# Two-layer graph attention: layer-1 mask transposed by DMA, layer 1 two slots later, aggregation two slots behind, DVE takes the layer-1 minimum first

## The chip, the cores and the metric

One core of one Trainium2 chip. Times are device microseconds (us). A change is judged on the median of timed runs; the rows come from one profiled execution of the kernel before.

## What is computed

Eight graphs (B) of 1024 nodes (N) with 128 features (D) and an integer matrix `adj`. Each of two layers normalises x, applies an attention over all 1024 nodes and adds the result to x. Cut to what matters:

```python
h = max(layernorm(x), 0)
# layer 0, rows i over columns j; entries of adj that are not 1..4 get -9e15
scores = leaky(einsum('bid,bjd->bij', h * a_0, h)) where adj == 1     # a_1, a_2, a_3 for adj 2, 3, 4
x = x + softmax(scores, axis=-1) @ h
h = max(layernorm(x), 0)
# layer 1, softmax over i (axis 1)
hw = h @ W;  s1 = hw @ a[:128];  s2 = hw @ a[128:]
e = leaky(s1[:, :, None] + s2[:, None, :])
att = softmax(where(adj > 0, e, -9e15), axis=1)
x = x + elu(att @ hw)
```

In these inputs adj holds only 0 and 1, so layer 0 needs one score matrix; the kernel has a general path behind a flag, which doesn't run.

## The kernel before

A graph has T = 8 tiles of 128 rows, so there are G = 64 tiles in all. The program is one loop over SLOTS = 77 slots, written out by hand for each of five engines: TensorE (PE), VectorE (DVE), ScalarE (ACT), GpSimd (POOL) and SyncE (SP, which issues the DMAs). Each engine runs its own list in order, and semaphores tie the lists together.

**Layer 0, tile m = n in slot n.** PE forms scores into `ps_score` (6 products of 128x512, L926 to L928, then `no_edge` added through an identity matmul, L931). ACT writes `z` = relu(4 s) (`relu0`, L458). DVE adds the scores and takes the row maximum (`top`, L642), which raises `z_ready`. POOL turns z into top - z (`below_top`, L387). PE transposes it into `ps_turn` (`turn_y`, L907, in the next slot), ACT takes the exponential (`exp0`, L464), PE multiplies by h (`mix`, L944), and DVE adds the result to x and takes statistics (`add_mix`, L650 to L655). `ps_score` has one buffer: the scores of the next tile wait for `z_ready`.

**Layer 1, tile v = n - LAG in slot n, LAG = 12.** ACT writes `n1` = relu(4 s1/5 + 0.8 s2) (`relu1`, L472, a slot ahead), POOL adds s1/5 (`leaky1`, L392). PE transposes the eight blocks of the mask column into `ps_mask` (`turn_mask`, L952). DVE computes minus mask plus n1 with its minimum (`low`, L663, one operand in PSUM and one in SBUF), ACT takes the exponential with its sum (`exp1`, L478), DVE scales hw by 1/sum (`scale_hw`, L674, L676), and PE adds the tile's products into `ps_agg` a slot later (`aggregate`, L963).

**Mask.** SP loads a tile of adj (512 KB); POOL turns it into 0 or -9e15 (`mask`, L365), three slots ahead of its scores.

**Once per graph (every 8 slots).** Statistics (`spread`, L596, L598), the inverse deviation on POOL (L370), the shift on DVE (`shifts`, L603), normalisation half on POOL (L377, L380) and half on ACT (L450), for both layers; the transpose of the new h and its split in high and low parts (`turn_h0`; ACT L442, L443; DVE `turned_h0`, L585, L587), h W and its two score columns (L979, `turn_s1`), the elu (L508, L714, L514), a check of the first path (`find_other0` and `find_other1`, L618 to L633), and the output y (L765).

Up to FILL = 11 layer 0 runs alone and keeps a second score buffer in `ps_agg`; from slot 12 both layers run together; from slot 65 only layer 1 is left. All rounds through `ps_turn` are strictly ordered: a round waits for `turn_taken` or `prob_ready` of the one before (`wait_taken`).

Of the kernel before, what the change touches and what calls it, by code (L numbers as in the profile page):

```python
# [36 lines left out]
STATS0_SLOTS, SPREAD0_SLOT, SHIFT0_SLOT, NORM0_SLOT, TURN0_SLOT = (-6, -5), -5, -4, -3, -2  # L37
SPREAD1_SLOTS, SHIFT1_SLOTS, HW_SLOT, S_SLOT = (5, 8), (6, 9), 10, 11
ELU_SLOT = LAG + T
# [18 lines left out]
def list_rounds():  # L58

    order = [("h0", 0)]  # L60
    for n in range(SLOTS):
        if 1 <= n <= G:
            order.append(("y", n - 1))
        for what, slot in (("h0", TURN0_SLOT), ("h1", HW_SLOT), ("s1", S_SLOT), ("hw", HW_SLOT)):
            b = graph_at(n, slot)
            if b is not None and (what, b) != ("h0", 0):
                order.append((what, b))
    return order
# [15 lines left out]
def gat_kernel(nc, x, adj, a_0, a_1, a_2, a_3, W, a, out):  # L84
# [4 lines left out]
    with ExitStack() as ctx:  # L89
# [22 lines left out]
        no_edge = [sb(f"no_edge{i}", [P, T, N], BF16) for i in range(3)]  # L112
# [15 lines left out]
        rstd = [sb(f"rstd{i}", [P, T]) for i in range(2)]  # L128
        shift = [sb(f"shift{i}", [P, T]) for i in range(2)]
# [3 lines left out]
        s1_fifth = sb("s1_fifth", [P, N])  # L133
        s2_08 = sb("s2_08", [P, T])
# [44 lines left out]
        mask_ready = sem("mask_ready")  # L179
        scores_done = sem("scores_done")  # L180
# [12 lines left out]
        shift_ready = [sem(f"shift_ready{i}") for i in range(2)]  # L193
        centred = [sem(f"centred{i}") for i in range(2)]
# [6 lines left out]
        mask_done = sem("mask_done")  # L201
# [80 lines left out]
        def _(sp):  # L282
# [9 lines left out]
            load_x(0)  # L292
# [9 lines left out]
            for n in range(SLOTS):  # L302

                for m in range(ADJ_RING, ADJ_RING + MASK_AHEAD) if n == 0 else ():
                    load_adj(m)
                if n + MASK_AHEAD + ADJ_RING < G:
                    load_adj(n + MASK_AHEAD + ADJ_RING)
                b = graph_at(n, T)
# [38 lines left out]
        def _(pool):  # L347
# [12 lines left out]
            def mask(m):  # L360

                b, t = divmod(m, T)
                pool.wait_ge(adj_loaded[m % ADJ_RING], 16 * (m // ADJ_RING + 1))
                after(pool, mask_done, T * (b - 2))
                pool.tensor_scalar(no_edge[b % 3][:, t, :], adj_in[m % ADJ_RING][:, :], -1.0, FAR,  # L365
                                   ALU.add, ALU.mult).then_inc(mask_ready, 1)

            def inverse_deviation(layer, cols, n):
                pool.wait_ge(var_ready[layer], n)
                pool.tensor_tensor(rstd[layer][:, cols], var_eps[layer][:, cols], halves[:, cols],  # L370
                                   ALU.pow).then_inc(rstd_ready[layer], 1)

# [17 lines left out]
            def leaky1(v):  # L390
                pool.wait_ge(relu1_ready, v + 1)
                pool.tensor_tensor(n1[v % N1_RING][:, :], n1[v % N1_RING][:, :], s1_fifth[:, :],  # L392
                                   ALU.add).then_inc(leaky1_ready, 1)

            inverse_deviation(0, slice(0, T), 1)
            normalise(x_sb[0], h[0], 0, 1, 1)
            for m in range(MASK_AHEAD):
                mask(m)
            for n in range(SLOTS):
# [9 lines left out]
                if b:  # L409
                    inverse_deviation(0, slice(0, T), b + 1)  # L410
# [21 lines left out]
        def _(act):  # L432
            def turned(what, out_, scale=1.0):

                act.wait_ge(turn_done, 2 * ROUND[what] + 2)
                nc.scalar.activation(out_, ps_turn[:, BANK:N], ACT.Copy, scale=scale).then_inc(turn_taken, 1)

            def turned_h0(b):
                for half in range(2):
                    cols = slice(half * BANK, (half + 1) * BANK)  # L440
                    act.wait_ge(turn_done, 2 * ROUND["h0", b] + half + 1)
                    nc.scalar.activation(h_hi[b % 2][:, cols], ps_turn[:, cols], ACT.Copy)  # L442
                    nc.scalar.activation(ah_hi[b % 2][:, cols], ps_turn[:, cols], ACT.Copy,  # L443
                                         scale=a0_fifth[:, 0:1]).then_inc(hi_ready, 1)
# [16 lines left out]
            def exp0(m):  # L461
                act.wait_ge(turn_done, 2 * ROUND["y", m] + 2)
# [4 lines left out]
            def relu1(v):  # L467
# [3 lines left out]
                after(act, agg_done, v - N1_RING + 1)  # L471
                nc.scalar.activation(n1[v % N1_RING][:, :], s1_fifth[:, :], ACT.Relu, bias=s2_08[:, u:u + 1],  # L472
# [660 lines left out]
```

## Time and profile before

| | |
|---|---|
| median of 3 runs | 570.32 us (570.13 to 571.49) |
| profiled execution | 572.54 us, span 570.8 us |
| PE busy | 491.6 us (86%) |
| DVE busy | 371.6 us (65%) |
| ACT busy | 342.3 us (60%) |
| POOL busy | 363.3 us (64%) |
| mean granted TensorE clock | 0.957 |

The span is from the first to the last instruction; the profiled time is 1.7 us more than its span. The shares are averages over three stages (layer 0 alone, both, layer 1 alone), so a share alone doesn't say which engine sets the time of a slot.

### The profile page before, as it was taken

The page shows a single profiled execution, that of the slowest core. Times are in us where ns is not written, and L with a number is a line of the kernel's source. Part 1 is how long each engine was busy: PE and PEld are TensorE (multiplying, and loading weights), DVE is VectorE, ACT ScalarE, POOL GpSimd, SP SyncE. Part 2 cuts the span into 40 slices and gives each one's busy share as a digit, 9 for nine tenths or more (in the row PEclk, how much of TensorE's full clock was granted, in tenths as well). Part 3 has the DMA queues.
Part 4 walks back from the last instruction along what each step waited for, and adds up shares of the span by engine and source line. Part 5 has one row for each costly group of instructions (what it writes and reads, how often), then busy time and mean ns, then how long its engine had stood idle before and what let it go on. Part 6 is the DMA issues. An engine that isn't in the chain of part 4 may idle for free.

```text
span 570.8 us, 10434 instructions
## 1 busy us (share of the span) xinstructions
PE 491.6 (86%) x3853; PEld 446.8 (78%) x3909; DVE 371.6 (65%) x1134; ACT 342.3 (60%) x466; POOL 363.3 (64%) x308
## 2 busy tenths in 40 slices
PE   1797989799988999699996999699996999987672
PEld 1586878799977999599995899589995999977572
DVE  1564557667775777857686677757777566775552
ACT  2345547556764757557675657647585567655662
POOL 5368439864785748867588647947488665671660
PEclk9999999899997999899998999979997999997898
DMA  7532422232132312213213321223123100100001
GB/s 229 175 117 75 148 75 75 75 111 76 37 112 75 101 49 75 82 66 113 75 52 98 111 75 68 80 76 111 38 75 111 38 2 2 38 1 2 18 20 40
DMA packets 26918, 42.72 MB, mean 75 GB/s; under 512 B 2160, under 2 KB 18672, under 8 KB 26864
## 3 DMA queue, kind: packets, MB, share of 16 engines
q1 hardware_dynamic: 26864, 42.02, 22.9%
q8 instruction: 32, 0.52, 0.4%
q14 instruction: 22, 0.18, 0.1%
HBM read 37.82 MB, written 4.19 MB: 74 GB/s over the span
## 4 chain that ended last, share of the span: by engine, by line
PE 32%; POOL 17%; issue 15%; DVE 7%; ACT 3%; DVEq 0%; POOLq 0%; ACTq 0%
PE ps_agg L963 10%; POOL n L392 7%; PE ps_mix L944 7%; PE ps_turn L907 6%; POOL no_edge L365 4%; POOL z L387 3%; PE ps_mask L952 2%; POOL rstd L370 2%; POOL h L377 2%; PE ps_score L928 1%; PE ps_score L926 1%; PE ps_turn L979 1%; PE ps_score L927 1%; PE ps_score L931 1%; DVE ah_lo L587 1%
## 5 line engine op out<-in xcount | busy, mean ns | idle before, releaser
L392 POOL TENSOR_TENSOR n<-n,s_fifth 128x1024 f32<-128x1024 f32 x64 | 152.2, 2378 | 52.3 <-ACT n L472 52.3
L387 POOL TENSOR_SCALAR z<-z,top 128x1024 f32<-128x1024 f32 x64 | 71.8, 1122 | 119.4 <-DVE top L642 119.2
L963 PE MATMUL ps_agg<-hw_scaled,n 128*128 128x128 f32 x1024 | 136.8, 290 | 7.5 <-DVE hw_scaled L676 7.5
L963 PEld LDWEIGHTS ps_agg<-hw_scaled,n 128*128 128x128 f32 x1024 | 127.8, 203 | 9.4 <-ACT n L478 8.0
L944 PE MATMUL ps_mix<-h,prob_t 128*128 128x129 f32 x1024 | 125.0, 274 | 0.8 <-issue 0.8
L944 PEld LDWEIGHTS ps_mix<-h,prob_t 128*128 128x128 f32 x1024 | 120.3, 191 | 2.0 <-issue 0.9
L478 ACT ACTIVATE n<-n,low 128x1024 f32<-128x1024 f32 x64 | 73.6, 1150 | 76.6 <-DVE low L663 76.2
L458 ACT ACTIVATE z<-ps_score 128x1024 f32<-128x1024 f32 x58 | 59.2, 1021 | 69.5 <-PE ps_score L931 69.5
L642 DVE CUSTOM_DVE_ANT_0 z<-ps_score,z 128x1024 f32<-128x1024 f32 x58 | 70.7, 1220 | 44.7 <-issue 44.5
L907 PE MATMUL ps_turn<-ident,z 128*128 128x128 f32 x512 | 71.9, 287 | 31.0 <-DVE ah_lo L587 30.7
L907 PEld LDWEIGHTS ps_turn<-ident,z 128*128 128x128 f32 x512 | 63.4, 149 | 43.0 <-issue 34.0
L464 ACT ACTIVATE prob_t<-ps_turn 128x1024 f32<-128x1024 f32 x64 | 65.2, 1019 | 33.7 <-PE ps_turn L907 33.6
L663 DVE CUSTOM_DVE_ANT_0 n<-ps_mask,n 128x1024 f32<-128x1024 bf16 x64 | 78.1, 1221 | 6.4 <-issue 6.3
L365 POOL TENSOR_SCALAR no_edge<-adj_in 128x1024 bf16<-128x1024 int32 x64 | 71.4, 1116 | 5.4
L472 ACT ACTIVATE n<-s_fifth,s 128x1024 f32<-128x1024 f32 x64 | 73.2, 1145 | 0.7
L926 PE MATMUL ps_score<-h_hi,ah_hi 128*128 128x512 f32 x116 | 51.0, 440 | 1.9 <-DVE ah_lo L587 1.9
L674 DVE RECIPROCAL rinv<-total 128x1 f32<-128x1 f32 x64 | 10.5, 164 | 63.7 <-ACT n L478 63.0
L952 PE MATMUL ps_mask<-ident_bf,no_edge 128*128 128x128 bf16 x512 | 42.2, 229 | 7.0 <-DVE low L663 7.0
L928 PE MATMUL ps_score<-h_hi,ah_lo 128*128 128x512 f32 x116 | 46.3, 399 | 0.0
L927 PE MATMUL ps_score<-h_lo,ah_hi 128*128 128x512 f32 x116 | 45.7, 394 | 0.0
L676 DVE TENSOR_SCALAR hw_scaled<-hw,rinv 128x128 f32<-128x128 f32 x64 | 42.6, 665 | 2.2
L952 PEld LDWEIGHTS ps_mask<-ident_bf,no_edge 128*128 128x128 bf16 x512 | 36.5, 103 | 8.5 <-DVE low L663 7.5
(95 smaller groups left out, 576.2 us busy)
## 6 DMA issues: line engine op xcount, KB each, us to landing
adj_in<-in_adj_dram SPq DMA_DIRECT2D x64, 512.0 KB, 3.4
x_sb<-in_x_dram SPq DMA_DIRECT2D x8, 512.0 KB, 4.2
out_dram<-y SPq DMA_DIRECT2D x8, 512.0 KB, 3.5
a_rel<-in_L_gnn_a_dram SPq DMA_DIRECT2D x4, 0.5 KB, 5.6
w_wide<-in_L_gnn_W_dram SPq DMA_DIRECT2D x1, 64.0 KB, 7.5
a_pair<-in_L_gnn_a_dram SPq DMA_DIRECT2D x2, 0.5 KB, 7.0
```

The costliest lines, as they stand in the source:

```text
L365: pool.tensor_scalar(no_edge[b % 3][:, t, :], adj_in[m % ADJ_RING][:, :], -1.0, FAR, ALU.add, ALU.mult).then_inc(mask_ready, 1)
L387: pool.tensor_scalar(z[m % Z_RING][:, :], z[m % Z_RING][:, :], -1.0, top0[b % 2][:, t:t + 1], ALU.mult, ALU.add).then_inc(y0_ready, 1)
L392: pool.tensor_tensor(n1[v % N1_RING][:, :], n1[v % N1_RING][:, :], s1_fifth[:, :], ALU.add).then_inc(leaky1_ready, 1)
L464: nc.scalar.activation(prob_t[m % PT_RING][:, :], ps_turn[:, :], ACT.Exp, scale=-1.0).then_inc(prob_ready, 1)
L472: nc.scalar.activation(n1[v % N1_RING][:, :], s1_fifth[:, :], ACT.Relu, bias=s2_08[:, u:u + 1], scale=4.0).then_inc(relu1_ready, 1)
L478: nc.scalar.activation(n1[v % N1_RING][:, :], n1[v % N1_RING][:, :], ACT.Exp, scale=-1.0, bias=low1[b % 2][:, u:u + 1], accum_out=total1[b ...
L642: nc.vector.tensor_tensor_reduce(out=z[m % Z_RING][:, :], in0=scores_bank(m)[:, :], in1=z[m % Z_RING][:, :], scale=1.0, scalar=-3e38, op0= ...
L663: nc.vector.tensor_tensor_reduce(out=n1[v % N1_RING][:, :], in0=ps_mask[:, :], in1=n1[v % N1_RING][:, :], scale=-1.0, scalar=3e38, op0=ALU ...
L907: ins = nc.tensor.transpose(ps_turn[:, c * P:(c + 1) * P], source(c), ident[:, :])
L944: ins = nc.tensor.matmul(ps_mix[:, 0:D + 1], prob_t[m % PT_RING][:, c * P:(c + 1) * P], h[b % 2][:, c, :], start=(c == 0), stop=(c == T - 1))
L952: ins = nc.tensor.transpose(ps_mask[:, c * P:(c + 1) * P], no_edge[b % 3][:, c, u * P:(u + 1) * P], ident_bf[:, :])
L963: ins = nc.tensor.matmul(ps_agg[:, c * P:(c + 1) * P], n1[v % N1_RING][:, c * P:(c + 1) * P], hw_scaled[v % 4][:, :], start=(u == 0 and c ...
```

## The change

1. **Mask of layer 1.** `no_edge` becomes a ring of four 128x1024 tiles. SP issues a DMA transpose of each tile into `mask_t` (three graphs deep, SBUF); the PE transposes into `ps_mask` are gone, and `low` reads `mask_t` in place of `ps_mask`. `mask(m)` on POOL now waits for the transpose of tile m - 4. The ring of adj has 3 tiles instead of 4 and the mask is made 2 slots ahead instead of 3.
2. **Distances.** LAG 12 becomes 14, FILL 11 becomes 14, `aggregate` runs two slots behind (AGG_BEHIND = 2), SLOTS becomes 80; `s1_fifth` and `s2_08` get two buffers.
3. **Order on DVE.** `low(v)` comes first in a slot, before `top(n)`; `add_mix` comes before `scale_hw`. After slot 65 `scale_hw` runs a slot later.
4. **h in halves.** The transpose of h for layer 0 is two rounds of four blocks in two slots (-3 and -2) with their splits; the first x is loaded in two halves, and its second half is normalised on DVE.
5. **Shift.** DVE writes `neg_mean`, POOL multiplies it by `rstd`; `shifts` on DVE is gone.
6. **End.** elu, exp, y and the output DMA go in halves.

```diff
-LAG = 12
-SLOTS = G + LAG + 1
-FILL = LAG - 1
-MASK_AHEAD = 3
-ADJ_RING, Z_RING, PT_RING, N1_RING = 4, 3, 2, 4
+LAG = 14
+AGG_BEHIND = 2
+SLOTS = G + LAG + AGG_BEHIND
+FILL = LAG
+MASK_AHEAD = 2
+ADJ_RING, EDGE_RING, Z_RING, PT_RING, N1_RING = 3, 4, 3, 2, 4
-STATS0_SLOTS, SPREAD0_SLOT, SHIFT0_SLOT, NORM0_SLOT, TURN0_SLOT = (-6, -5), -5, -4, -3, -2
+STATS0_SLOTS, SPREAD0_SLOT, SHIFT0_SLOT, NORM0_SLOT, TURN0_SLOTS = (-7, -6), -6, -5, -4, (-3, -2)
...
+            def turn_mask(m):
+                b, t = divmod(m, T)
+                sp.wait_ge(mask_ready, m + 1)
+                after(sp, w1_ready, T * (b - 2))
+                sp.dma_start_transpose(mask_t[b % 3][:, :, t * P:(t + 1) * P],
+                                       no_edge[m % EDGE_RING][:, :]).then_inc(mask_turned[m % EDGE_RING], 16)
...
             def mask(m):
-                b, t = divmod(m, T)
                 pool.wait_ge(adj_loaded[m % ADJ_RING], 16 * (m // ADJ_RING + 1))
-                after(pool, mask_done, T * (b - 2))
-                pool.tensor_scalar(no_edge[b % 3][:, t, :], adj_in[m % ADJ_RING][:, :], -1.0, FAR,
+                after(pool, scores_done, m - EDGE_RING + 1)
+                after(pool, mask_turned[m % EDGE_RING], 16 * (m // EDGE_RING))
+                pool.tensor_scalar(no_edge[m % EDGE_RING][:, :], adj_in[m % ADJ_RING][:, :], -1.0, FAR,
                                    ALU.add, ALU.mult).then_inc(mask_ready, 1)
...
             def low(v):
-                dve.wait_ge(mask_done, v + 1)
+                if u == 0:
+                    for turned_ in mask_turned:
+                        dve.wait_ge(turned_, 16 * (T // EDGE_RING) * (b + 1))
                 dve.wait_ge(leaky1_ready, v + 1)
                 gate(gate_low)
                 nc.vector.tensor_tensor_reduce(
-                    out=n1[v % N1_RING][:, :], in0=ps_mask[:, :], in1=n1[v % N1_RING][:, :], scale=-1.0,
+                    out=n1[v % N1_RING][:, :], in0=mask_t[b % 3][:, u, :], in1=n1[v % N1_RING][:, :], scale=-1.0,
...
             for n in range(SLOTS):
                 v = n - LAG
                 elu = graph_at(n, ELU_SLOT)
+                if 0 <= v < G:
+                    low(v)
+                if n > G + 1 and v - 1 < G:
+                    scale_hw(v - 1)
                 for m in score_tiles(n):
                     top(m)
...
-                if 0 <= v < G:
-                    low(v)
...
-                if 0 <= v < G:
-                    scale_hw(v)
                 if 1 <= n <= G:
                     add_mix(n - 1)
+                if 0 <= v < G and n <= G:
+                    scale_hw(v)
...
-                if 0 <= v < G:
-                    turn_mask(v)
-                if 0 <= v - 1 < G:
-                    aggregate(v - 1)
+                if 0 <= v - AGG_BEHIND < G:
+                    aggregate(v - AGG_BEHIND)
```

DVE in a slot of the part where both layers run, before. The names are those of the tiles, with buffer numbers; ISA rows are the fused add-and-reduce of `top` and of `low`:

```order
L642 ISA top_0 128x1
L603 SCALAR_TENSOR_TENSOR shift<-mv,rstd 128x8 [waits rstd_ready0]
L574 MEMSET gate_low 128x1 [waits leaky1_ready,mask_done]
L663 ISA n_0,low_1<-ps_mask,n_0 128x1024
L663 ISA low_1 128x1
L714 SCALAR_TENSOR_TENSOR elu_sum<-ps_agg,x_1 128x512 [waits elu_neg_ready] x2
L674 RECIPROCAL rinv<-total_1 128x1 [waits turn_taken,agg_done,att_ready]
L676 TENSOR_SCALAR hw_scaled<-hw,rinv 128x128 [waits rinv1_ready]
L650 RECIPROCAL rinv_0<-ps_mix 128x1 [waits mix_done]
```

And now, a slot without once-per-graph work:

```order
L613 MEMSET gate_low 128x1 [waits leaky1_ready]
L698 ISA n_2,low_1<-mask_t,n_2 128x1024
L698 ISA low_1 128x1
L613 MEMSET gate_top 128x1 [waits relu0_ready]
L675 ISA z,top_1<-ps_score,z 128x1024
L675 ISA top_1 128x1
L683 RECIPROCAL rinv_1<-ps_mix 128x1 [waits mix_done]
L685 SCALAR_TENSOR_TENSOR x_2<-ps_mix,rinv_1,x_sb 128x128 [waits rinv0_ready]
L688 BN_STATS stats<-x_2 128x6 [waits x1_ready]
L709 RECIPROCAL rinv<-total_1 128x1 [waits agg_done,att_ready]
L711 TENSOR_SCALAR hw_scaled<-hw,rinv 128x128 [waits rinv1_ready]
```

`low` stands ahead of `top`, waits for POOL's `leaky1_ready` alone, and has both inputs in SBUF.

POOL in the same part of the program, before:

```order
L392 TENSOR_TENSOR n_3<-n_3,s_fifth 128x1024 [waits relu1_ready]
L365 TENSOR_SCALAR no_edge<-adj_in 128x1024 [waits mask_done,adj_loaded2]
L387 TENSOR_SCALAR z<-z,top_0 128x1024 [waits z_ready]
L392 TENSOR_TENSOR n_0<-n_0,s_fifth 128x1024 [waits relu1_ready]
```

And now:

```order
L416 TENSOR_SCALAR z<-z,top_1 128x1024 [waits z_ready]
L421 TENSOR_TENSOR n_2<-n_2,s_fifth 128x1024 [waits relu1_ready]
L391 TENSOR_SCALAR no_edge<-adj_in 128x1024 [waits mask_turned2,scores_done,adj_loaded0]
L416 TENSOR_SCALAR z<-z,top_0 128x1024 [waits z_ready]
L421 TENSOR_TENSOR n_3<-n_3,s_fifth 128x1024 [waits relu1_ready]
```

The order `leaky1`, `mask`, `below_top` is as it was; the waits of `mask` are others.

SP now issues a transpose with each load:

```order
L296 DMA adj_in<-in_adj_dram 128x1024 [waits mask_ready]
L307 DMA_TRANSPOSE mask_t<-no_edge 128x8x128 [waits w1_ready,mask_ready]
L296 DMA adj_in<-in_adj_dram 128x1024 [waits mask_ready]
L307 DMA_TRANSPOSE mask_t<-no_edge 128x8x128 [waits w1_ready,mask_ready]
```

64 such transposes of 128x1024 bf16 (256 KB) stand between the loads.

## Rows read from the trace of the kernel before

**Rows 1.** Timeline of PE in a plain slot: start us, us, engine, line.

```profile
254.23 0.47 PE L926 MATMUL ps_score<-h_hi,ah_hi 128*128 128x512 f32 x1
...
257.01 0.61 PE L952 MATMUL ps_mask<-ident_bf,no_edge 128*128 128x128 bf16 x8
257.46 2.00 PE L963 MATMUL ps_agg<-hw_scaled,n 128*128 128x128 f32 x16
...
261.01 0.48 PE L926 MATMUL ps_score<-h_hi,ah_hi 128*128 128x512 f32 x1
```

**Rows 2.** Waits in total (us, times, longest us), and one of them in PE's timeline.

```profile
PE ps_turn L907 <- DVE ah_lo L587: 30.7, 7, 5.1
...
306.51 1.94 PE L907 MATMUL ps_turn<-ident,z 128*128 128x128 f32 x8 [5.07 <-DVE ah_lo L587]
```

**Rows 3.** Timeline of POOL, two slots.

```profile
258.75 1.12 POOL L387 TENSOR_SCALAR z<-z,top 128x1024 f32<-128x1024 f32 x1 [0.72 <-DVE top L642]
259.83 2.37 POOL L392 TENSOR_TENSOR n<-n,s_fifth 128x1024 f32<-128x1024 f32 x1
262.29 1.04 POOL L365 TENSOR_SCALAR no_edge<-adj_in 128x1024 bf16<-128x1024 int32 x1
...
292.05 1.74 POOL L377 TENSOR_SCALAR h<-x_sb,rstd,shift 128x128 f32<-128x128 f32 x4
...
294.46 2.36 POOL L392 TENSOR_TENSOR n<-n,s_fifth 128x1024 f32<-128x1024 f32 x1
```

**Rows 4.** Timeline of DVE and POOL around one `top` and `low`.

```profile
263.00 0.36 DVE L618 TENSOR_SCALAR found<-rinv 128x8 f32<-128x8 f32 x1
263.39 0.17 DVE L619 SCALAR_TENSOR_TENSOR found<-top,found 128x8 f32<-128x8 f32 x1
...
264.33 1.23 DVE L642 CUSTOM_DVE_ANT_0 z<-ps_score,z 128x1024 f32<-128x1024 f32 x1
...
265.49 1.22 DVE L663 CUSTOM_DVE_ANT_0 n<-ps_mask,n 128x1024 f32<-128x1024 bf16 x1
265.67 1.12 POOL L387 TENSOR_SCALAR z<-z,top 128x1024 f32<-128x1024 f32 x1 [2.33 <-DVE top L642]
```

**Rows 5.** Timeline of DVE and POOL where both want SBUF.

```profile
296.77 1.21 DVE L765 SCALAR_TENSOR_TENSOR y<-elu_sum,elu_exp 128x1024 f32<-128x1024 f32 x1
296.91 1.97 POOL L365 TENSOR_SCALAR no_edge<-adj_in 128x1024 bf16<-128x1024 int32 x1
...
511.48 2.34 POOL L392 TENSOR_TENSOR n<-n,s_fifth 128x1024 f32<-128x1024 f32 x1
511.54 2.30 DVE L603 SCALAR_TENSOR_TENSOR shift<-mv,rstd 128x4 f32<-128x4 f32 x1 [1.13 <-POOL rstd L370]
```

**Rows 6.** Timeline, the one place where DVE waits for `leaky1`.

```profile
529.68 2.35 POOL L392 TENSOR_TENSOR n<-n,s_fifth 128x1024 f32<-128x1024 f32 x1 [8.41 <-ACT n L472]
...
532.21 1.23 DVE L663 CUSTOM_DVE_ANT_0 n<-ps_mask,n 128x1024 f32<-128x1024 bf16 x1
```

**Rows 7.** Timeline of PE, layer 0 alone, then first and last slots with both.

```profile
15.90 0.80 PE L926 MATMUL ps_score<-h_hi,ah_hi 128*128 128x512 f32 x1 [1.94 <-DVE ah_lo L587]
...
28.57 0.47 PE L926 MATMUL ps_agg<-h_hi,ah_hi 128*128 128x512 f32 x1
...
33.06 0.47 PE L926 MATMUL ps_score<-h_hi,ah_hi 128*128 128x512 f32 x1
...
55.20 1.06 PE L907 MATMUL ps_turn<-ident,z 128*128 128x128 f32 x8 [2.15 <-DVE ah_lo L587]
...
82.21 0.47 PE L926 MATMUL ps_score<-h_hi,ah_hi 128*128 128x512 f32 x1
...
503.33 1.04 PE L907 MATMUL ps_turn<-ident,z 128*128 128x128 f32 x8
```

**Rows 8.** Timeline, last `low`.

```profile
555.55 1.23 DVE L663 CUSTOM_DVE_ANT_0 n<-ps_mask,n 128x1024 f32<-128x1024 bf16 x1
```

**Rows 9.** DMA issues: KB each, median us from issue to landing.

```profile
adj_in<-in_adj_dram SPq DMA_DIRECT2D x64, 512.0 KB, 3.4
```

More of the change, by code:

```diff
@@ L63, in list_rounds @@
             order.append(("y", n - 1))
-        for what, slot in (("h0", TURN0_SLOT), ("h1", HW_SLOT), ("s1", S_SLOT), ("hw", HW_SLOT)):
+        for what, slot in (("h0a", TURN0_SLOTS[0]), ("h0b", TURN0_SLOTS[1]), ("h1", HW_SLOT), ("s1", S_SLOT),
+                           ("hw", HW_SLOT)):
             b = graph_at(n, slot)
-            if b is not None and (what, b) != ("h0", 0):
+            if b is not None and (what, b) not in order[:2]:
                 order.append((what, b))
@@ L128, in gat_kernel @@
         rstd = [sb(f"rstd{i}", [P, T]) for i in range(2)]
+        neg_mean = [sb(f"neg_mean{i}", [P, T]) for i in range(2)]
         shift = [sb(f"shift{i}", [P, T]) for i in range(2)]
@@ L707, in _ @@
                                             ALU.mult, ALU.mult).then_inc(wa_ready, 1)
-                if 0 <= v < G:
-                    low(v)
+                for half, slot in enumerate(TURN0_SLOTS):
+                    b = graph_at(n, slot)
+                    if b:
+                        turned_h0(b, half)
+                if n + 1 == SLOTS:
+                    find_other1(elu)
+                    nc.vector.tensor_reduce(other_any[:, :], other[:, :], AX.X, ALU.max).then_inc(other_ready, 1)
                 if elu is not None:
@@ L757, in _ @@
                     find_other0(b)
-                if elu is not None:
+                if elu is not None and n + 1 < SLOTS:
                     find_other1(elu)
@@ L901, in wait_taken, with turn @@
                     pe.wait_ge(turn_taken, TAKEN[ROUNDS[k - 1]])
-            def turn(what, source):
+            def turn(what, source, blocks=range(T)):
                 wait_taken(what)
-                for c in range(T):
+                for c in blocks:
                     ins = nc.tensor.transpose(ps_turn[:, c * P:(c + 1) * P], source(c), ident[:, :])
@@ L990, in _ @@
             pe.wait_ge(consts_ready, 4)
-            turn_h0(0)
+            for half in range(2):
+                turn_h0(0, half)
             for n in range(SLOTS):
@@ L1020, in _ @@
                     turn_s1(b)
-                b = graph_at(n, TURN0_SLOT)
-                if b:
-                    turn_h0(b)
+                for half, slot in enumerate(TURN0_SLOTS):
+                    b = graph_at(n, slot)
+                    if b:
+                        turn_h0(b, half)
                 if 1 <= n <= G:
```

245 lines of the change are left out of this document (131 added, 114 removed).

## Prediction

> **What bounds the kernel now.** I read the timeline of PE first, to see how long a slot is and what fills it. A plain slot runs from scores to scores in 6.78 us, with PE's four kinds of work end to end [rows 1]: PE sets the slot. From the first slot with both layers to the last scores, 52 slots take 82.21 to 503.33, 421 us or 8.10 us a slot [rows 7]. So 1.3 us a slot on average is once-per-graph work and waits. The totals of the waits name the largest: PE's turn of z waits for DVE's `ah_lo`, 7 times, 30.7 us in all, 5.07 us in the case shown [rows 2]. Then I read the timelines of POOL and DVE, which have slack now, for the loops that the new order closes.
>
> Two more facts come from them. **The two engines shut each other out of SBUF.** A small operation with two SBUF inputs takes 0.17 us (L619 [rows 4]); the shift (L603, 128x4, two SBUF inputs), started 0.06 us behind `leaky1`, took 2.30 us and ended with it [rows 5]. The other way round, `mask` took 1.97 us instead of 1.04 [rows 3, 5] when y (L765, two SBUF inputs) had begun 0.14 us ahead. `top` and `low`, with one operand in PSUM, take 1.23 and 1.22 us [rows 4], and overlap POOL's work freely. **Who comes first after `leaky1`:** `mask` starts 2.46 us behind the start of `leaky1` [rows 3]; `low`, in the one place where it waits for `leaky1`, starts 2.53 us behind it [rows 6]. `mask` is 0.07 us ahead.
>
> The Trainium skill, page SBUF — State Buffer, section on the two separate sides, states this as a lock: a DVE operation with two SBUF inputs and a GpSimd operation that reads SBUF exclude each other for the whole instruction. The trace agrees, by the rows just named. It speaks against this change: `low` was outside the lock and is now inside. By rows and rule the sum is the 563 us below; if `low` stayed outside, it is rival (b).
>
> **The change, part by part.**
>
> *PE work removed.* The mask's turn holds PE 257.46 - 257.01 = 0.45 us a slot [rows 1], 29 us over 64. If PE still set the slot, it would be 6.78 - 0.45 = 6.33 us.
>
> *The new loop.* On DVE `low(v)` now stands before `top(n)`. POOL's order is `leaky1(v)`, `mask`, `below_top(n)`, `leaky1(v+1)`. So `leaky1` -> `low` -> `top` -> `below_top` -> next `leaky1` is a chain that must pass once a slot; before, `top` did not wait for the slot's `leaky1`. Without exclusion it costs 2.53 [rows 6] + 1.16 (265.49 - 264.33, two reduces in a row) + 1.34 (265.67 - 264.33, `top` to `below_top`) [rows 4] + 1.08 (259.83 - 258.75) [rows 3] = 6.11 us, just under PE's 6.33. With exclusion and `mask` first, `low` waits for the end of `mask`: from the start of `leaky1` 2.46 + 1.04, then 1.01 to `top` (1.16 less 0.15, since L603 ended 0.02 us after its holder, 513.84 against 513.82, and not 0.17), 1.34, 1.08: **6.93 us**. That is 0.15 above the slot of before and 0.60 above PE. It takes back more than the 0.45 that PE saves.
>
> *Once a graph, on this loop.* Before, these lay in POOL's or DVE's slack. Normalisation on POOL puts 294.46 - 292.05 = 2.41 us [rows 3] between `below_top` and `leaky1`, twice: 4.8. The two halves of y stand before a `low` and exclude `mask`: about 1.2, the length of L765 [rows 5]. The checks are four small dependent operations, 0.2 us apart; the first ends with `leaky1` and the others fall behind `mask`, as L618 now took 0.36 us behind a mask and L619 0.17 [rows 4]: 0.8, twice. In the slot of h W, DVE's copies, statistics and spread, now all in one slot (about 2.8 us behind `leaky1`'s end), make `low` some 2.0 late, and POOL's power 0.5: 2.5. Spread and `neg_mean` elsewhere: 0.7. Sum 10.8. A graph is 8 x 6.93 + 10.8 = 66.2 us, **8.28 us a slot**.
>
> *h in halves.* The waits of 30.7 us go: the splits are done on DVE while POOL runs `leaky1`, and PE has slack in the loop. What is late next is `low`, not PE. The shift on POOL is a small operation beside `top`; I cost it at nothing, and 0.2 a graph if it isn't covered.
>
> *Distances.* Scores 0 to 14 instead of 0 to 11 are made while layer 0 runs alone, at 33.06 - 28.57 = 4.49 us each [rows 7]. The head before is 82.21 - 15.90 = 66.3 us [rows 7]. After: 66.3 + 3 x 4.49 - 2.15 (the wait for `ah_lo` at 55.20 [rows 7]) - 0.7 (POOL's normalisation, later used) = 77.0. First scores start earlier, because the first x is handled in halves: the power on 4 columns and half the statistics, some 3 us; I take 13.0 for 15.90. Slot 15 starts at 90.0. There are 49 full slots left, not 52: 49 x 8.28 = 405.7, to 495.7.
>
> *The end.* Layer 1 alone runs 14 slots. POOL (2.37 us [rows 3]) and `low` (1.15 behind its start) exclude each other here too: 3.5 us each, 49 us, plus about 7 for graph 7's normalisation, elu and two outputs. From the last `low` to the end was 570.8 - 555.55 = 15.2 us [rows 8]; halves of elu, y and output give back about 3: 12. Sum: 495.7 + 56 + 12 = 563.7 us of span, against 570.8. The profiled time was 572.54, the median 570.32: less 2.2 and plus 1.7 for what lies outside the span, **563 us**.
>
> *The DMA transposes* have no row before. From below: nothing that anyone waits for, as `low` uses them 9 to 16 slots later and `mask` 4 slots later. From above: a load of 512 KB lands in 3.4 us [rows 9]; half the bytes at that rate would be 1.7, but eight blocks each at that latency one after another 27 us. I take it as hidden, nearest to the load's row, and keep the upper end as a rival. The Trainium skill, page VectorE: DVE Perf Modes, section on the three transpose paths, gives 1.309 us for a 128x128 bf16 block through the crossbar; eight in a row would be an estimated 10.5 us by that page, which would set the slot. No row here shows it.
>
> **The rivals.**
> (a) *`low` wins the race, or is held in few slots.* The gap is 0.07 us only. Then the loop is 6.11 and PE's 6.33 sets the plain slot; the graph's extras shrink to about 9.5, as the checks no longer fall behind a mask that holds `low`. 49 x (6.33 + 1.19) = 368, total 90 + 368 + 56 + 12 = 526. For it: a recorded start need not be the moment at which SBUF is taken. Against: L603, 0.06 us behind, was held [rows 5].
> (b) *No exclusion for this operation.* PE's 6.33 and extras of 8 a graph: 49 x 7.33 = 359; the end at 2.6 a slot, 43. Total about 503. Against it: both directions in [rows 5] concern two SBUF inputs, which `low` now has.
> (c) *The transposes set the slot, slower than before.* `mask(m)` waits for the transpose of m - 4, so a transpose that takes longer than a slot holds POOL, the scores' mask and PE. The head has 15 slots of 4.49: at 5.0 us a transpose the head grows by 7.6 and the gain is gone; that is the point from which it decides. At 10 us: 13 + 64 x 10 + the end of 68 = 721; at 6 us, 563 + 23 = 586. For it: the bound above has no row. Against: 4 slots of distance and 3.4 us a load.
> (d) *The loop costs more than I count:* races of the power and of y for SBUF, 0.3 us a slot more, 49 x 0.3 = 15: 578.
>
> **How the numbers follow.** Main case (563, its own range 552 to 575) 0.45; (a) 0.17; (b) 0.08; (c) 0.18; (d) 0.12. About 0.3% is what a measurement can tell here, 568.6 to 572.0. Of the main case 0.33 lie below this, 0.06 inside and 0.06 above; (a) and (b) are faster, (d) and nearly all of (c) slower. Faster 0.60, same 0.07, slower 0.33. The range 515 to 592 leaves out (b) and most of (c) beyond 6 us a transpose, 0.19 in all.
>
> **What the profile of the changed kernel would show.** The rows of `low`, now reading `mask_t`, take about 2.1 us in the middle part, start 0.1 us behind `mask` and end with a free SBUF behind it; at 1.2 us each, (a) or (b) holds. POOL: `leaky1` to `leaky1` 6.9 us in a plain slot. PE idle before scores, released by DVE's `top`, and the wait for `ah_lo` gone. In the last part `low` 3.5 us apart. `mask` waiting for a DMA, or transposes landing later than 5 us, means (c). The sum is wrong if plain slots are not 6.9, or if PE's granted clock falls in its new gaps, so that PE comes back on the path.

## The result: 554.7 us, and the profile after

| | before | after |
|---|---|---|
| median | 570.9 us (4 runs) | 554.74 us (4 runs, 552.64 to 555.37) |
| ratio | | 0.9699 [0.968, 0.9718] |
| span of the profiled execution | 570.8 | 553.5 |
| PE, DVE, ACT, POOL busy | 491.6, 371.6, 342.3, 363.3 | 462.2, 414.8, 341.6, 400.7 |
| mean granted TensorE clock | 0.957 | 0.974 |

The change saves 3.0%; 1.3% was forecast. The span falls in three stretches, read from PE's timeline as the rows of [rows 7] were:

| stretch | forecast | after |
|---|---|---|
| start to the scores of slot 15 | 90.0 | 102.0 |
| to the scores of the last tile, 48 slots | 397.4 (8.28 each) | 367.0 (7.65 each) |
| from there to the end | 76.3 | 84.6 |
| span | 563.7 | 553.5 |

The forecast was 30.4 us too long in the middle, 12.0 too short ahead of it and 8.3 too short behind. Of all the executions below, one of the four of e11 was in a slower state (553.6 us); it is left out of e11's median. The middle tells why the forecast missed. First the waits in total (us, times, longest), the lines that answer to [rows 2], and the DMA issues (the last number is us to landing), which answer to [rows 9]:

```profile
PE ps_score L973 <- DVE top L675: 24.5, 20, 1.9
...
PE ps_turn L951 <- DVE ah_lo L625: 7.3, 4, 3.9
```

```profile
adj_in<-in_adj_dram SPq DMA_DIRECT2D x64, 512.0 KB, 3.8
...
mask_t<-no_edge SPq DMA_TRANSPOSE x64, 4.4
```

The wait of 30.7 us for `ah_lo` is 7.3, PE now waits for `top`, and a transpose lands in 4.4 us, less than a slot. Now one plain slot: PE's timeline, which answers to [rows 1].

```profile
264.33 0.48 PE L973 MATMUL ps_score<-h_hi,ah_hi 128*128 128x512 f32 x1
...
266.25 1.04 PE L951 MATMUL ps_turn<-ident,z 128*128 128x128 f32 x8
267.12 1.95 PE L1002 MATMUL ps_agg<-hw_scaled,n 128*128 128x128 f32 x16
268.91 1.95 PE L991 MATMUL ps_mix<-h,prob_t 128*128 128x129 f32 x16
270.62 0.48 PE L973 MATMUL ps_score<-h_hi,ah_hi 128*128 128x512 f32 x1
```

PE without a gap: 6.29 us (6.33 forecast). Beside it POOL, and DVE:

```profile
263.82 1.12 POOL L416 TENSOR_SCALAR z<-z,top 128x1024 f32<-128x1024 f32 x1
264.91 2.39 POOL L421 TENSOR_TENSOR n<-n,s_fifth 128x1024 f32<-128x1024 f32 x1
267.38 2.08 POOL L391 TENSOR_SCALAR no_edge<-adj_in 128x1024 bf16<-128x1024 int32 x1
269.82 1.12 POOL L416 TENSOR_SCALAR z<-z,top 128x1024 f32<-128x1024 f32 x1 [0.36 <-DVE top L675]
```

```profile
265.59 1.79 DVE L711 TENSOR_SCALAR hw_scaled<-hw,rinv 128x128 f32<-128x128 f32 x1
267.34 1.22 DVE L698 CUSTOM_DVE_ANT_0 n<-mask_t,n 128x1024 f32<-128x1024 bf16 x1
...
268.50 1.22 DVE L675 CUSTOM_DVE_ANT_0 z<-ps_score,z 128x1024 f32<-128x1024 f32 x1
```

`leaky1` ends at 267.30. `low` starts at 267.34 and takes its free 1.22 us; `mask`, 0.04 us behind it, is the one that is held and takes 2.08 instead of 1.04 [rows 3]. The exclusion is as forecast, its winner isn't. With `low` first, `mask` runs out beside `top`, which it doesn't disturb, and `below_top` comes 6.00 us after the one before it, not 6.93. `scale_hw` (L711) takes 0.29 us when POOL is idle, and took 1.79 here: it is held until `leaky1` ends. The free one, in the last part of the same run:

```profile
505.66 0.29 DVE L711 TENSOR_SCALAR hw_scaled<-hw,rinv 128x128 f32<-128x128 f32 x1
```

In five slots of eight it is DVE's own work, mostly once a graph, that holds `low` back, and not `leaky1`. The slot of h W:

```profile
256.19 2.18 DVE L711 TENSOR_SCALAR hw_scaled<-hw,rinv 128x128 f32<-128x128 f32 x1
258.29 0.55 DVE L780 COPY hw<-ps_turn 128x390 f32<-128x390 f32 x1
258.77 0.41 DVE L783 COPY hw<-ps_mix 128x260 f32<-128x260 f32 x1
259.10 0.85 DVE L794 BATCH_NORM_STATS2 stats<-x_sb 128x6 f32<-128x128 f32 x4
...
260.83 1.22 DVE L698 CUSTOM_DVE_ANT_0 n<-mask_t,n 128x1024 f32<-128x1024 bf16 x1
```

`leaky1` started at 255.89 here, so `low` is 4.94 us behind it instead of 2.43.

PE's granted clock isn't what made the middle shorter than forecast. In the middle it was 0.96 before, 0.99 after and 0.98 in e13 (below), the run that turns the order round. In after, the two graphs in which it fell for a stretch to the lower level (1.2 GHz) took 62.2 and 62.5 us and the two behind them, at the full 2.4 GHz, 61.9; the order is worth 2.6 a graph.

### The profile page after: what moved, and what is told of

The parts are those of the page before. It is cut to its first block, busy times and chain, and to the rows that moved or that the text cites. A ratio compares the mean times of both kernels' runs of the same rounds, so it can differ in the third digit from the quotient of the medians.

```text
span 553.5 us, 9576 instructions
## 1 busy us (share of the span) xinstructions
PE 462.2 (83%) x3360; PEld 409.8 (74%) x3397; DVE 414.8 (75%) x1150; ACT 341.6 (62%) x474; POOL 400.7 (72%) x329
## 4 chain that ended last, share of the span: by engine, by line
issue 32%; DVE 30%; PE 28%; POOL 4%; ACT 3%; DMA 1%; DVEq 0%; SPq 0%; POOLq 0%
DVE hw_scaled L711 7%; PE ps_agg L1002 7%; PE ps_mix L991 6%; PE ps_turn L951 5%; DVE x L685 2%; DVE y L810 2%; PE ps_turn L1019 2%; DVE found L651 2%; DVE ah_lo L625 2%; PE ps_score L973 2%; DVE h_lo L623 2%; PE ps_score L975 2%; PE ps_score L978 2%; PE ps_score L974 2%; ACT n L506 1%
## 5 line engine op out<-in xcount | busy, mean ns | idle before, releaser
L421 POOL TENSOR_TENSOR n<-n,s_fifth 128x1024 f32<-128x1024 f32 x64 | 156.0, 2438 | 22.7 <-ACT n L500 22.7
L1002 PE MATMUL ps_agg<-hw_scaled,n 128*128 128x128 f32 x1024 | 128.3, 280 | 18.8 <-DVE hw_scaled L711 17.2
L1002 PEld LDWEIGHTS ps_agg<-hw_scaled,n 128*128 128x128 f32 x1024 | 122.4, 196 | 20.5 <-issue 20.5
L698 DVE CUSTOM_DVE_ANT_0 n<-mask_t,n 128x1024 f32<-128x1024 bf16 x64 | 83.1, 1299 | 45.9 <-issue 45.4
L486 ACT ACTIVATE z<-ps_score 128x1024 f32<-128x1024 f32 x57 | 58.4, 1025 | 91.3 <-PE ps_score L978 91.3
L391 POOL TENSOR_SCALAR no_edge<-adj_in 128x1024 bf16<-128x1024 int32 x64 | 87.0, 1360 | 5.4
L973 PE MATMUL ps_score<-h_hi,ah_hi 128*128 128x512 f32 x114 | 51.5, 452 | 26.4 <-DVE top L675 24.5
L951 PE MATMUL ps_turn<-ident,z 128*128 128x128 f32 x512 | 67.3, 275 | 5.9 <-DVE ah_lo L625 3.4
L711 DVE TENSOR_SCALAR hw_scaled<-hw,rinv 128x128 f32<-128x128 f32 x64 | 70.2, 1097 | 2.3
L396 POOL TENSOR_TENSOR rstd<-var_eps,halves 128x4 f32<-128x4 f32 (+1 forms) x25 | 43.8, 1752 | 18.8 <-DVE var_eps L637 18.3
L973 PEld LDWEIGHTS ps_score<-h_hi,ah_hi 128*128 128x128 f32 x114 | 21.8, 191 | 34.4 <-DVE top L675 29.8
L978 PE MATMUL ps_score<-no_edge,ident_bf 128*128 128x512 bf16 x82 | 28.7, 401 | 2.2
```

The lines of the kernel that those rows point to most:

```text
L391: pool.tensor_scalar(no_edge[m % EDGE_RING][:, :], adj_in[m % ADJ_RING][:, :], -1.0, FAR, ALU.add, ALU.mult).then_inc(mask_ready, 1)
L698: nc.vector.tensor_tensor_reduce(out=n1[v % N1_RING][:, :], in0=mask_t[b % 3][:, u, :], in1=n1[v % N1_RING][:, :], scale=-1.0, scalar=3e38 ...
L711: nc.vector.tensor_scalar(hw_scaled[v % 4][:, :], hw[b % 2][:, u, 0:D], rinv1[:, v % 2:v % 2 + 1], None, ALU.mult).then_inc(scaled_ready, 1)
L951: ins = nc.tensor.transpose(ps_turn[:, c * P:(c + 1) * P], source(c), ident[:, :])
L973: nc.tensor.matmul(out_, a_hi[:, tile], hi[:, cols], start=True, stop=False)
L1002: ins = nc.tensor.matmul(ps_agg[:, c * P:(c + 1) * P], n1[v % N1_RING][:, c * P:(c + 1) * P], hw_scaled[v % 4][:, :], start=(u == 0 and c ...
```

## The experiments

All medians of 3 rounds, each against the kernel before on the same chip, whose median went from 570.9 to 572.5 us: differences of some 2 us between runs say little. The last three columns are read from PE's timeline and the span, as in the table above (a graph is the mean of the four from slot 23 to slot 55, eight slots each). "After" is the changed kernel.

| run | median us | ratio | slot 15 at | a graph | from the last scores |
|---|---|---|---|---|---|
| after | 554.7 | 0.970 [0.968, 0.972] | 102.0 | 62.1 | 84.6 |
| e1 mask forced first | 578.0 | 1.009 [1.006, 1.011] | 101.8 | 66.3 | 87.2 |
| e2 `low` from PSUM | 540.9 | 0.944 [0.940, 0.947] | 100.8 | 61.8 | 76.4 |
| e3 and no transposes | 542.8 | 0.946 [0.941, 0.950] | 101.0 | 61.7 | 76.3 |
| e4 mask turned by PE | 554.0 | 0.967 [0.963, 0.971] | 101.1 | 63.2 | 76.3 |
| e5 `top` first | 559.0 | 0.978 [0.975, 0.980] | 102.1 | 63.0 | 84.7 |
| e6 h in one slot | 564.0 | 0.987 [0.984, 0.990] | 107.1 | 62.8 | 85.3 |
| e7 LAG 12 | 563.2 | 0.985 [0.983, 0.988] | 106.8 | 62.9 | 84.5 |
| e8 check at the end | 537.1 | 0.938 [0.935, 0.941] | 101.9 | 59.8 | 80.9 |
| e9 PSUM at the end | 544.7 | 0.953 [0.952, 0.955] | 100.1 | 62.1 | 74.0 |
| e10 aggregation one behind | 569.9 | 0.998 [0.995, 1.001] | 100.8 | 62.9 | 95.4 |
| e11 three edits | 532.0 | 0.930 [0.928, 0.933] | 100.9 | 59.8 | 75.7 |
| e12 and scaling on ACT | 525.3 | 0.919 [0.918, 0.921] | 100.1 | 58.4 | 76.8 |
| e13 a wait ahead | 570.8 | 0.998 [0.996, 1.001] | 102.2 | 64.8 | 85.0 |
| e14 a wait behind | 554.6 | 0.969 [0.966, 0.971] | 101.8 | 62.1 | 84.5 |
| e15 waits moved | 525.5 | 0.918 [0.915, 0.921] | 100.9 | 58.6 | 76.1 |

### Who comes first after `leaky1`: e1, e13, e14

e1, in `low`:

```diff
                 dve.wait_ge(leaky1_ready, v + 1)
+                dve.wait_ge(mask_ready, min(v + LAG + MASK_AHEAD + 1, G))
```

> The changed kernel (554.7 us) with one wait more: low on DVE also waits for the mask that stands behind leaky1 on POOL, so that the mask always comes first, as the forecast had it. Theory A (in the changed kernel low takes SBUF ahead of the mask wherever it already waits for leaky1, which is what made plain slots 6.0 us and not 6.93): low moves from 2.42 to about 3.5 us behind the start of leaky1 in the four slots of a graph where it started at 2.42; plain slots go from 6.0 to about 7.0, up to 1.1 x 4 = 4.4 us a graph less what TensorE's 6.3 us already hides, 6 graphs: 575 to 581 us. Rival B (order of the two did not matter, TensorE or the once-per-graph work sets the slot): under 3 us more, 555 to 558.

578.0 us, as theory A: in this form the order of the two is worth 23 us. `leaky1` follows `leaky1` by 7.2 to 7.3 us in plain slots, 0.3 more than the forecast's 6.93, since `low` here waits for the signal of `mask`, not for SBUF.

What decides the order stayed open. In the trace of after, `low` starts 0.04 us behind `leaky1`'s end in 19 of the 20 cases of the first 480 us in which it waits for `leaky1`, ahead of `mask` wherever one follows. The other one is tile 0, where four more waits (`mask_turned`) stand ahead of it: 0.21 us behind, and `mask` first. In the kernel before, `low` had two waits, `mask_done` and `leaky1_ready`, and started 2.53 us behind `leaky1`'s start [rows 6] instead of 2.43. e13 and e14 each give `low` one wait more, for a semaphore met since the start.

```diff
+                dve.wait_ge(consts_ready, 4)        # e13
                 dve.wait_ge(leaky1_ready, v + 1)
+                dve.wait_ge(consts_ready, 4)        # e14
                 gate(gate_low)
```

> The changed kernel with one wait more on DVE, ahead of low's wait for leaky1_ready: for consts_ready, met since the first microseconds. Theory L (a second wait makes low start 0.20 us behind leaky1's end instead of 0.04, so that mask, 0.08 behind, takes SBUF): the order turns in all slots where low waits, the time goes to that of the run with mask forced first, 574 to 579 us. Rival M (low wins for another reason, a wait that is met costs nothing): 553 to 556 us.

> As the run before it, with the wait for consts_ready behind the one for leaky1_ready. Theory L (the number of waits decides, whichever stands first): 574 to 579 us. Rival N (only a wait that stands behind delays, or only one ahead): this run and the one before it differ by some 20 us.

e13: 570.8 us, below the 574 of theory L, but one wait that is already met costs 16 us. e14: 554.6 us, nothing. The timelines of POOL and of DVE in e13:

```profile
279.40 2.36 POOL L421 TENSOR_TENSOR n<-n,s_fifth 128x1024 f32<-128x1024 f32 x1
281.85 1.04 POOL L391 TENSOR_SCALAR no_edge<-adj_in 128x1024 bf16<-128x1024 int32 x1
285.23 1.13 POOL L416 TENSOR_SCALAR z<-z,top 128x1024 f32<-128x1024 f32 x1 [2.34 <-DVE top L675]
286.32 2.37 POOL L421 TENSOR_TENSOR n<-n,s_fifth 128x1024 f32<-128x1024 f32 x1
```

```profile
281.90 0.06 DVE L613 MEMSET gate_low<- 128x1 f32 x1 [4.70 <-POOL n L421]
281.94 2.03 DVE L699 CUSTOM_DVE_ANT_0 n<-mask_t,n 128x1024 f32<-128x1024 bf16 x1
```

Now `mask` starts 0.09 us ahead, takes its free 1.04, and `low` takes 2.03: from `leaky1` to `leaky1` 6.92 us. That is the forecast's picture and its 6.93, made by 0.14 us of start. So theory L holds for a wait ahead; for one behind it fails, rival N: the place of the wait counts, not the number. Why a met wait ahead delays and one behind doesn't, no run shows.

### The mask's new way: e2, e3, e4, e9

In e2 `ps_mask` holds a constant tile, written once at the start, so the kernel leaves out the mask of layer 1:

```diff
-                    out=n1[v % N1_RING][:, :], in0=mask_t[b % 3][:, u, :], in1=n1[v % N1_RING][:, :], scale=-1.0,
+                    out=n1[v % N1_RING][:, :], in0=ps_mask[:, :], in1=n1[v % N1_RING][:, :], scale=-1.0,
```

> The changed kernel with low reading a constant tile in PSUM instead of mask_t (this leaves the mask of layer 1 out of the result); DMA transposes and all waits stay. It prices the exclusion of low and POOL alone. Theory A (in the part with both layers the mask's delay by low is covered by low and top, and the exclusion costs only where layer 1 runs alone, leaky1 of one tile against low of the one before): slots of the middle part unchanged within 0.1 us, the last part up to 1 us less per tile, 14 tiles: 540 to 553 us. Rival B, the forecast's case without exclusion: slots down to TensorE's 6.3 plus 1, about 503 us.

e3 leaves the same out, and also drops the transposes and what waits for them:

```diff
-                if n + MASK_AHEAD < G:
-                    turn_mask(n + MASK_AHEAD)
...
-                after(pool, mask_turned[m % EDGE_RING], 16 * (m // EDGE_RING))
```

> As the run before it (low reads a constant tile in PSUM, layer-1 mask left out), and the 64 DMA transposes are not issued at all, with the waits for them gone. Theory A (transposes hidden): the same as the run before it within 1.5 us. Rival C (the transposes hold back the loads of adj, SyncE's queue or SBUF): more than 3 us faster than the run before it.

540.9 and 542.8 us. Without the exclusion of `low`, a graph of the middle is 0.3 us shorter and the end 8.2: theory A. Without the transposes nothing gets faster: the medians are 1.9 us apart the other way, the ranges of the two overlap and the spans are 541.3 and 541.2. The transposes are hidden.

e4 puts part 1 back, with the mask in its three graph buffers and no transposes on SP:

```diff
+                if 0 <= v < G:
+                    turn_mask(v)
                 if 0 <= v - AGG_BEHIND < G:
                     aggregate(v - AGG_BEHIND)
```

> The changed kernel with part 1 undone: TensorE transposes the mask column into ps_mask again, 0.45 us a slot, low reads PSUM, no DMA transposes. Orders and distances stay as changed. Theory A (TensorE sets only the plain slots, two to three in eight; the others wait for DVE's top): 0.45 x 3 x 6 graphs = 8 us more at most, and less the last part's gain of the exclusion gone: 550 to 563 us. Rival D (the 0.45 us a slot taken off TensorE is the whole gain): 0.45 x 48 = 22 us lost, back to 570 or more.

554.0 us, the time of after. The whole middle costs 7.2 us more, 1.2 a graph; the end is 8.3 us shorter. So the DMA transposes taken alone gain nothing: what PE saves in the middle, `low` pays at the end, where the timelines of POOL and DVE show it (after):

```profile
502.10 2.36 POOL L421 TENSOR_TENSOR n<-n,s_fifth 128x1024 f32<-128x1024 f32 x1 [0.67 <-ACT n L500]
```

```profile
502.12 3.42 DVE L698 CUSTOM_DVE_ANT_0 n<-mask_t,n 128x1024 f32<-128x1024 bf16 x1
```

`low` of one tile starts 0.02 us behind `leaky1` of the next, and waits for all of it: 3.42 us instead of 1.22. e9 keeps both gains: for the 13 tiles that run alone PE, idle there, copies the mask into the free `ps_score`.

```diff
+            def carry_mask(v):                      # once a slot, from slot 65 on
...
+                pe.wait_ge(w1_ready, v)
+                for c in range(0, N, BANK):
+                    ins = nc.tensor.matmul(ps_score[:, c:c + BANK], ident_bf[:, :], mask_t[b % 3][:, u, c:c + BANK],
+                                           start=True, stop=True)
+                ins.then_inc(mask_carried, 1)
```

> The changed kernel, but for the 13 tiles of layer 1 that run alone TensorE copies the transposed mask into ps_score through the identity (two products of 128x512) and low reads it there. Theory A (the exclusion of low and leaky1 costs nearly all in that part; there the run with low on PSUM was 8.3 us shorter): 545 to 549 us, slots of the middle part unchanged. Rival I (the copy's wait for low of the tile before takes the place of the exclusion): 553 to 556 us.

544.7 us, 10 less than after, at the lower edge of theory A. The groups of `low` in e9 (busy, mean ns of one):

```profile
L705 DVE CUSTOM_DVE_ANT_0 n<-mask_t,n 128x1024 f32<-128x1024 bf16 x51 | 63.1, 1237 | 43.0 <-issue 42.5
L705 DVE CUSTOM_DVE_ANT_0 n<-ps_score,n 128x1024 f32<-128x1024 f32 x13 | 15.9, 1221 | 0.3 <-issue 0.2
```

### The other parts: e5, e6, e7, e10

```diff
-                if 0 <= v < G:                      # e5: DVE, low behind top
-                    low(v)
                 for m in score_tiles(n):
                     top(m)
+                if 0 <= v < G:
+                    low(v)
```

> The changed kernel (554.7 us) with the order on DVE as it was before: top(n) ahead of low(v). Theory A (the slot is set by the loop leaky1, low, top, below_top, which exists only because low stands ahead of top): the loop is opened, TensorE's 6.3 us comes back as the floor, slots of 8.4 and 9.6 us with POOL's normalisation shrink most: 535 to 550 us. Rival E (the new order is what gained, since it makes low, exp1 and the sums ready in time): slower, 560 to 570 us.

559.0 us, 4 more: the sign of rival E, one short of its 560. The loop is opened and PE's wait for `top` falls from 24.5 to 8.6 us, but `scale_hw` takes longer (mean 1421 ns against 1097), and a graph is 0.9 us longer. Opening the loop gained nothing; my theory on it falls.

```diff
-... TURN0_SLOTS = (-7, -6), -6, -5, -4, (-3, -2)
+... TURN0_SLOTS = (-7, -6), -6, -5, -4, (-2, -2)      # e6
-LAG = 14
+LAG = 12      # e7; relu1(v + 1) behind the turn of s1 in that slot
-AGG_BEHIND = 2
+AGG_BEHIND = 1      # e10
```

> The changed kernel with both halves of the transpose of h for layer 0 in one slot, -2, where they stood before, instead of slots -3 and -2. Theory A (the split in two slots is what ended the wait for ah_lo): one wait of 2 to 3 us per graph comes back, 7 graphs: 562 to 575 us. Rival F (in the changed kernel the slot waits for DVE's low and top anyway, so one slot or two is the same): 553 to 558 us.

564.0 us: theory A, the wait is back in PE's totals (e6):

```profile
PE ps_turn L951 <- DVE ah_lo L625: 28.1, 8, 5.3
```

But it doesn't return graph by graph as time. Of the 7.8 us that the span is longer, 5.2 lie ahead of slot 15 and 2.0 in the middle. There the wait largely takes the place of others: PE's wait for `top` is 12.0 us in all instead of 24.5, the one for `scale_hw` 9.4 instead of 17.2.

> The changed kernel with LAG 12 as before (layer 1 twelve slots behind, so two tiles fewer run alone at either end and two more together). From the rows of the changed kernel: a tile of layer 0 alone costs 4.5 us, a tile of layer 1 alone about 5 (84.6 us of the end over 16 slots), a slot with both 7.64. Theory A (a pair made together is cheaper than apart): 2 x (4.5 + 5.0 - 7.64) = 3.7 us less, 549 to 553 us. Rival G (the two slots more of distance hide a chain, such as s1 to relu1 to leaky1): 556 to 565 us.

563.2 us, 8.5 more where I expected 3.7 less: rival G. Tile 15 comes 4.9 us later, about as the price per tile has it (two slots with both layers for two without are 2 x (7.64 - 4.5) = 6.3). The middle is 3.2 us longer in all, and the end, with two tiles fewer alone, takes the same 84.5 where the price has 10 less. Moving LAG moves which once-per-graph work shares a slot, and the price leaves that out; that this is the cause is not shown, nor which meeting costs.

> The changed kernel with the aggregation one slot behind, as before, instead of two. Theory A (scale_hw is held by leaky1 up to 2 us, so TensorE would wait for it one slot behind): 1 us in each of four slots of a graph in which low waits, 6 graphs, less TensorE's slack there: 558 to 575 us. Rival J (the second slot is not needed, TensorE has slack wherever scale_hw is late): 552 to 556 us, one slot less at the end included.

569.9 us, 15 more: theory A in sign and size, but not in place. Only 0.8 a graph, 4.1 in all, is lost in the middle; the end is 10.8 us longer. There `scale_hw(v-1)` stands behind `low(v)`, and PE waits for it 21 times, 36.6 us in all, longest 6.8, where after has 17.2 in 8.

### Towards a better kernel: e8, e11, e12, e15

e8 keeps `top0`, `rinv0`, `low1` and `total1` for all 64 tiles and makes the check of the first path once, at the end. (`gate_low` also gets two buffers; that wasn't timed alone.)

```diff
...
-                b = graph_at(n, CHECK0_SLOT)
-                if b is not None:
-                    find_other0(b)
-                if elu is not None and n + 1 < SLOTS:
-                    find_other1(elu)
```

> The changed kernel with the check of the first path made once at the end, on 128x64 instead of eight times twice on 128x8; tops, sums and minima are kept for all graphs. Theory A (what DVE does between scale_hw and low is on the loop wherever it stands behind leaky1's end): slots of 7.5 and 7.4 us go to TensorE's 6.3, 1.2 + 0.8 us a graph, 7 graphs, less about 1 us at the end: 539 to 545 us. Rival H (these small operations lie in slack, or TensorE sets those slots): 552 to 556 us.

537.1 us, 17.7 less than after and 2 below the range of theory A. Eight tiny operations a graph, 0.17 us each when free, were worth 13.0 us in the middle and 3.7 at the end, because they stood ahead of `low` and the first was held to the end of `leaky1` (1.62 us, after):

```profile
249.03 1.62 DVE L651 TENSOR_SCALAR found<-rinv 128x8 f32<-128x8 f32 x1
250.68 0.17 DVE L652 SCALAR_TENSOR_TENSOR found<-top,found 128x8 f32<-128x8 f32 x1
250.88 0.89 DVE L654 TENSOR_TENSOR other<-other,found 128x8 f32<-128x8 f32 x1
```

e11 adds e9's edit to e8, and this on POOL:

```diff
+            pool.wait_ge(first_ready, 1)
             for m in range(MASK_AHEAD):
                 mask(m)
```

> Three edits together: the check once at the end (measured alone: 17.6 us less), low from PSUM for the tiles that run alone (expected 8 less), and the first masks on POOL only after DVE has normalised its half of the first x, which took 3.53 us for four operations beside them, against 1.65 us for the same four on ACT (about 2 less). Theory A (the three lie in different parts and add up): 525 to 530 us. Rival (they share a cause, or the middle part falls to TensorE's floor and no further): 533 to 538 us.

532.0 us, between the two ranges: they gain less than the sum, since e8 and e9 both shorten the end (75.7 together; 80.9 and 74.0 alone). The third edit does what it should, as DVE's half of the first x shows, after and e11:

```profile
8.22 3.53 DVE L724 TENSOR_SCALAR h<-x_sb,rstd,shift 128x128 f32<-128x128 f32 x4 [1.35 <-POOL shift L399]
```

```profile
8.23 1.12 DVE L732 TENSOR_SCALAR h<-x_sb,rstd,shift 128x128 f32<-128x128 f32 x4 [0.70 <-POOL shift L403]
```

Slot 15 moves by 1.1 us only, no more than it differs between runs that leave the head alone (100.1 to 102.2).

In e12 DVE keeps the reciprocal and ACT scales, behind `exp1`:

```diff
+                nc.scalar.activation(hw_scaled[v % 4][:, :], hw[b % 2][:, u, 0:D], ACT.Copy,
+                                     scale=rinv1[:, v % 2:v % 2 + 1]).then_inc(scaled_ready, 1)
```

> As the run before it, and the scaling of hw by 1/sum on ACT instead of DVE. On DVE it takes 0.43 us free and up to 2.2 us held by leaky1, and stands ahead of what DVE does once a graph, such as var_eps and y, and so ahead of low. Theory A (it is on the loop in three slots of eight, about 0.5 us each): 6 x 1.5 = 9 us less than the run before it. Rival K (the next operation with two inputs in SBUF is held in its place, or ACT becomes late with relu0): within 2 us of the run before it.

525.3 us, 7 less where theory A had 9. The operation's groups, after and e12:

```profile
L711 DVE TENSOR_SCALAR hw_scaled<-hw,rinv 128x128 f32<-128x128 f32 x64 | 70.2, 1097 | 2.3
```

```profile
L522 ACT ACTIVATE hw_scaled<-hw,rinv 128x128 f32<-128x128 f32 x64 | 25.0, 392 | 0.0
```

e15 adds, on DVE, ahead of `add_mix`:

```diff
+                if 0 <= v + 1 < G and (v + 1) % T == 0:
+                    for turned_ in mask_turned:
+                        dve.wait_ge(turned_, 16 * (T // EDGE_RING) * ((v + 1) // T + 1))
```

> The best kernel so far (525.3 us: check once at the end, low from PSUM for the tiles that run alone, first masks later, scaling on ACT) with the four waits for mask_turned moved from low at the first tile of a graph to the slot before it, ahead of add_mix. Theory L: low wins SBUF at that tile too, 1 us a graph where the loop sets that slot, 5 graphs: 519 to 524 us. Rival M: unchanged, 524 to 527 us.

e15: 525.5 us, no gain (rival M), although `low` of tile 0 of the first six graphs now starts 0.04 us behind `leaky1`. From that tile's `leaky1` to the next are 9.4 us in e12 and in e15 alike, from the second graph on: the race doesn't set that slot. e12 is the best kernel, 8.1% under the one before.

## Why the prediction was wrong, step by step

- **The exclusion**: right. It held `mask` (2.08 us), `low` (3.42), `scale_hw` (2.18) and DVE's first normalisation (3.53). The Trainium skill, page SBUF — State Buffer, section on the two separate sides, says of the shared pair that whoever starts first gets it for the whole instruction; the rows agree, and 0.04 us of start was enough.
- **"`mask` is 0.07 us ahead"**: the step that failed, the order of the two at `leaky1`'s end. The 2.53 us of `low` [rows 6] was read where `low` had two waits. The change itself takes one, `mask_done`, away, and `low` then starts 2.43 us behind the start of `leaky1`, 0.04 ahead of `mask`. e13 turns the race back and gives 570.8; the race is worth 16 us. Rival (a) had this mechanism, at 0.17. Its time, 526, is 28 us short of the span of 553.5; some 21 of these lie in the head and the end, which it shares with the forecast.
- **The loop's sum, 6.93**: right once `mask` is first, 6.92 in e13. With `low` first it is 6.00, where the rival had 6.11, and PE's 6.29 is the floor.
- **Once a graph, 10.8**: in the form that was forecast (e13) 64.8 - 8 x 6.93 = 9.4. It is 1.4 a graph too large; its parts were not measured one by one.
- **h in halves**: right that the wait goes, 30.7 us to 7.3; worth 9.2 us by e6, most of it in the head. **DMA transposes hidden**: right (e3), rival (c) is out. The upper bound of 27 us was far off: eight blocks land in 4.4. The Trainium skill, page VectorE: DVE Perf Modes, section The three transpose paths, has 1.309 us for one block, an estimated 10.5 for eight in a row; the rows here differ from that estimate, and the measurement decides.
- **The head, 90.0 for 102.0**: mis-sized in each part. First scores at 14.4, not 13.0: 1.4. From there to the third tile 11.3 us against 8.2 before: 3.1; not because of the 3.53 us, since in e11, without them, it is 11.3 again (10.0 in e13, with the head of after, so over 1 us of it differs from run to run). The cause stays open. Graph 1's h costs 14.5 - 9.0 (two slots of 4.5) = 5.5, against 5.0 in one slot before; I had taken 2.85 off: 3.4. h W and s1 of graph 0: 14.4 - 9.0 = 5.4 against 12.7 - 9.0 = 3.7: 1.7. Graph 2's h now falls into the head, which I hadn't seen: 11.5 - 9.0 = 2.5. Sum 12.1.
- **The end, 76.3 for 84.6**: too short by 8.3. A held `low` costs up to 2.2 us (3.42 instead of 1.22), where the sum adds about 0.9 a tile for the exclusion (3.5 against the 2.6 of rival (b)). Without the exclusion it is 76.4 (e2).

In spans, e13 has 567.5 against the 563.7 of the forecast that it answers to: the head 12.2 more, the end 8.7 more, the middle 17.1 less. Of these 17.1 the extras are 1.4 x 6 = 8.4; of the rest 5.3 lie in the last graph, whose slots prepare no further one: the last two take 6.28 us each, where a full graph has 9.4 and 8.4. The race then takes 14.0 off the span and 16 off the median.

So the errors of the sum nearly cancelled in the span, by luck, and the step that failed decided the miss. There was luck in the sign too: with `mask` first, as forecast, the median is 570.8, a ratio of 0.998 [0.996, 1.001], and there is no gain at all. The change is faster only because the order fell the other way.

## What to carry to other kernels

Where two engines exclude each other, the order at a release is decided by hundredths of a microsecond, so a start read from a row holds only for an instruction with the same waits: force each order once and time both. Of a small operation on a shared port the length when free says little; what stands behind it does, and moving eight of them off the loop was worth more than the whole change. Price parts stage by stage: a part can gain in the middle and lose as much at the end.

## What the runs showed that was not expected

- A semaphore wait that has long been met, ahead of the one that matters, makes the DVE operation start 0.17 to 0.18 us behind the end of POOL's instead of 0.04; behind it, it costs nothing (e13, e14). The Trainium skill, page Perfetto Trace Analysis, section Per-instruction lifecycle, says that an instruction with its wait goes into a hardware wait queue while the sequencer decodes the next; whether that is the cause, no run here shows.
- Not only operations with two SBUF inputs are held: a scaling of 128x128 with one (L711, L724) is too, 0.29 us free and up to 2.2 held. That is why so much of DVE's work stands on the loop.
- A DMA transpose of 128x1024 bf16, SBUF to SBUF, lands in 4.4 us, 64 of them beside the loads of adj, which go from 3.4 to 3.8 us.
